# Gated attention with a routed layer on eight cores: positions ahead of the norm, mask rows in quarters, other step spacing

## The diff under test

Positions are gathered first and copied at the 14th of 18 empty steps ahead of the norm (it was behind the norm, with 12 empty steps ahead of it), and their tiles lie elsewhere. Mask rows come in four gathers of 512 columns from a mask of eight pieces a row. In a quarter, 32 partitions hold one octant of 32 rows, so that a transpose yields 128 of the chosen rows side by side, and a write to `mt_scr` has pieces of 128 numbers where it had 32. The lists for that are made by 16 more small matmuls. Mask turns stand at every fourth value turn and at empty steps 3 and 14. A round of choice has 6 empty steps, not 5; the two score turns of a key tile take a step each; ScalarE runs the side schedule 4 steps behind, not 3.

```diff
-GATHER_STEPS = 12
+GATHER_STEPS = 18
+POS_STEP = 13
+ACT_LAG = 4
-ROUND_STEPS = 5
+ROUND_STEPS = 6
-    m_in = ein("m", [2 * S, S // 2])
+    m_in = ein("m", [8 * S, S // 8])
-    th, tw, tz = ff(28, 512), ff(30, 512), fi(32, 512)
+    th, tw, tz = ff(8, 512), ff(10, 512), fi(12, 512)
@@ tensor, list of rows
+            for g in range(16):
+                m = e.matmul(b[:, 4 + g:5 + g], dig4[0:2, g * 128:(g + 1) * 128], tokhl[0:2, 2 * NT:2 * NT + 1], start=True, stop=True)
@@ tensor, sc(fp, kc), inside the loop over h
-                TURN[("sc", fp, kc)] = t.k
-                yield True
+                    TURN[("sc", fp, kc)] = t.k
+                    yield True
@@ vector, list of rows and ahead of the norm
+            for h in range(2):
+                e.tensor_scalar(selh[:, 16 * h:16 * h + 16], self_[:, 4:20], 8.0, small[:, 7 + h:8 + h], ALU.mult, ALU.add).then_inc(*c.up(sem["v_own"]))
-            for _ in range(GATHER_STEPS):
+            for n in range(GATHER_STEPS):
+                if n == POS_STEP:
+                    e.wait_ge(sem["dPO"], 16 * 4)
+                    e.tensor_copy(posf, posc).then_inc(sem["v_pos"], 1)
+                    AT["pos"] = side.now
                 yield None
@@ vector, behind the norm
-            e.wait_ge(sem["dPO"], 16 * 4)
-            e.tensor_copy(posf, posc).then_inc(sem["v_pos"], 1)
-            AT["pos"] = side.now
@@ vector, value turns
-                if n % 3 == 1 and n < 15:
-                    mask_rows(2 + n // 3)
+                if n % 4 == 1:
+                    mask_rows(2 + n // 4)
                 yield True
             for n in range(MASK_STEPS):
-                if n == 10:
-                    mask_rows(7)
+                if n in (3, 14):
+                    mask_rows(6 + n // 14)
                 yield None
@@ vector, mask_rows(n)
-            e.transpose(m2, m1).then_inc(sem["v_mt"], 1)
+            for a in range(4):
+                m = e.transpose(m2.rearrange("p (b a j) -> p a b j", a=4, b=16)[:, a, :, :], m1.rearrange("p (a b j) -> p a b j", a=4, b=16)[:, a, :, :])
+            m.then_inc(sem["v_mt"], 1)
@@ scalar
-            if i >= 3:
-                side.step(i - 3)
+            if i >= ACT_LAG:
+                side.step(i - ACT_LAG)
@@ sync
-                        e.dma_start(out=mt_scr[h * 2048:(h + 1) * 2048, k * 128 + 32 * g:k * 128 + 32 * g + 32].rearrange("(b i) q -> i b q", i=32),
-                                    in_=m2[32 * g:32 * g + 32, :].rearrange("i (b j) -> i b j", j=32)).then_inc(sem["dMT"], 16)
+                        e.dma_start(out=mt_scr[1024 * g + 512 * h:1024 * g + 512 * h + 512, k * 128:(k + 1) * 128].rearrange("(b i) q -> i b q", i=32),
+                                    in_=m2[32 * g:32 * g + 32, :].rearrange("i (b q) -> i b q", q=128)).then_inc(sem["dMT"], 16)
@@ gpsimd
+        for k in range(4):
+            gather(posc[:, k:k + 1], pos_in, k, "dPO")
         e.wait_ge(sem["dSTW"], 16)
...
-        for k in range(4):
-            gather(posc[:, k:k + 1], pos_in, k, "dPO")
@@ gather_mask
-        e.indirect_dma_start(m1, None, m_in, IndirectOffsetOnAxis(selh[:, 4 * h + k:4 * h + k + 1], 0),
-                             bounds_check=2 * S - 1, oob_is_err=False).then_inc(sem["dM1"], 16)
+        for a in range(4):
+            e.indirect_dma_start(m1[:, 512 * a:512 * a + 512], None, m_in, IndirectOffsetOnAxis(selh[:, 16 * h + 4 * k + a:16 * h + 4 * k + a + 1], 0),
+                                 bounds_check=mtop, oob_is_err=False).then_inc(sem["dM1"], 16)
```

More of the change, by code:

```diff
@@ L52, in host_constants @@
     inv64 = 10000.0 ** (-2.0 * rows_j / 64.0)
+    oct_ = (2.0 * (np.arange(128) // 32)).astype(np.float32).reshape(128, 1)
     return {
@@ L61, in host_constants @@
         "c_small": np.concatenate([np.arange(1, 129, dtype=np.float32).reshape(128, 1),
-                                   inv64.astype(np.float32).reshape(128, 1), sgn.reshape(128, 1), eps], 1),
+                                   inv64.astype(np.float32).reshape(128, 1), sgn.reshape(128, 1), eps,
+                                   oct_, oct_ + 1.0, np.where(np.arange(128) % 32 == 31, 2.0 * S, 0.0).astype(np.float32).reshape(128, 1)], 1),
         "c_tok": np.arange(S, dtype=np.int32).reshape(NT, 128).T.copy(),
@@ L72 @@
     ("c_upper", [128, 128], BF16), ("c_ones", [128, 128], BF16), ("c_kpad", [128, 64], BF16),
-    ("c_before", [32, 32], BF16), ("c_small", [128, 7], F32),
+    ("c_before", [32, 32], BF16), ("c_small", [128, 10], F32),
     ("c_tok", [128, NT], I32), ("c_tokhl", [128, 2 * NT + 1], BF16), ("c_iota", [128, KSEL], F32),
@@ L270, in build_program @@
     before = sb("before", [32, 32], BF16)
-    small = sb("small", [128, 7], F32)
+    small = sb("small", [128, 10], F32)
     tok = sb("tok", [128, NT], I32)
@@ L298, in build_program @@
     tokhl = sb("tokhl", [128, 2 * NT + 1], BF16)
-    self_ = sb("self_", [128, 4], F32)
+    self_ = sb("self_", [128, 20], F32)
     padc = sb("padc", [128, 1], F32)
     selc = sb("selc", [128, 4], I32)
-    selh = sb("selh", [128, 8], I32)
+    selh = sb("selh", [128, 32], I32)
     posc = sb("posc", [128, 4], I32)
@@ L336, in build_program @@
     digits = fb(60, KSEL)
+    dig4 = fb(8, 4 * KSEL)
     hnt = fb(0, DC * 512).rearrange("p (c t) -> p c t", c=DC)
@@ L346, in build_program @@
     hn = fb(60, D)
-    th, tw, tz = ff(28, 512), ff(30, 512), fi(32, 512)
-    tzf = ff(32, 512)
+    th, tw, tz = ff(8, 512), ff(10, 512), fi(12, 512)
+    tzf = ff(12, 512)
     fq = [fb(36 + 2 * j, 512) for j in range(2)]
@@ L543, in ffn @@
             for k in range(4):
-                m = e.matmul(b[:, k:k + 1], digits[0:2, k * 128:(k + 1) * 128], tokhl[0:2, 2 * NT:2 * NT + 1], start=True, stop=True)
+                e.matmul(b[:, k:k + 1], digits[0:2, k * 128:(k + 1) * 128], tokhl[0:2, 2 * NT:2 * NT + 1], start=True, stop=True)
+            for g in range(16):
+                m = e.matmul(b[:, 4 + g:5 + g], dig4[0:2, g * 128:(g + 1) * 128], tokhl[0:2, 2 * NT:2 * NT + 1], start=True, stop=True)
             m.then_inc(*t.up(sem["p_turn"]))
@@ L1027, in ffn @@
             e.wait_ge(sem["v_turn"], t.k)
+            e.tensor_copy(dig4[0:2, :].rearrange("p (g r j) -> p g r j", g=16, r=4),
+                          digits[0:2, :].rearrange("p (g j) -> p g j", j=32).unsqueeze(2).broadcast_to([2, 16, 4, 32])).then_inc(*c.up(sem["v_own"]))
             e.tensor_scalar(padc, kpad[:, 0:1], -2.0 * S, 2.0 * S, ALU.mult, ALU.add).then_inc(sem["v_dig"], 1)
@@ L1032, in ffn @@
             b = turn()
-            e.tensor_copy(self_, b[:, 0:4]).then_inc(*t.up(sem["v_turn"]))
+            e.tensor_copy(self_, b[:, 0:20]).then_inc(*t.up(sem["v_turn"]))
             e.wait_ge(sem["v_turn"], t.k)
@@ L1036, in ffn @@
             e.tensor_tensor(self_[:, 3:4], self_[:, 3:4], padc, ALU.add).then_inc(*c.up(sem["v_own"]))
+            e.tensor_tensor(self_[:, 19:20], self_[:, 19:20], small[:, 9:10], ALU.add).then_inc(*c.up(sem["v_own"]))
             own()
-            e.tensor_copy(selc, self_).then_inc(sem["v_idx"], 1)
+            for h in range(2):
+                e.tensor_scalar(selh[:, 16 * h:16 * h + 16], self_[:, 4:20], 8.0, small[:, 7 + h:8 + h], ALU.mult, ALU.add).then_inc(*c.up(sem["v_own"]))
+            e.tensor_copy(selc, self_[:, 0:4]).then_inc(sem["v_idx"], 1)
             yield True
-            for _ in range(GATHER_STEPS):
+            for n in range(GATHER_STEPS):
[3 more added lines that the diff above has]
+                    AT["pos"] = side.now
                 yield None
@@ L1284, in mask_rows @@
         def mask_rows(n):
-            e.wait_ge(sem["dM1"], 16 * (n + 1))
+            e.wait_ge(sem["dM1"], 64 * (n + 1))
             if n:
                 e.wait_ge(sem["dMT"], 16 * 4 * n)
-            e.transpose(m2, m1).then_inc(sem["v_mt"], 1)
+            for a in range(4):
+                m = e.transpose(m2.rearrange("p (b a j) -> p a b j", a=4, b=16)[:, a, :, :], m1.rearrange("p (a b j) -> p a b j", a=4, b=16)[:, a, :, :])
+            m.then_inc(sem["v_mt"], 1)
             AT[("mt", n)] = side.now
@@ L1543, in scalar_prog @@
                 e.activation(bt, bx, AF.Tanh, bias=nmh[:, j // 2:j // 2 + 1], scale=r1h[:, j // 2:j // 2 + 1]).then_inc(sem["a_bt"], 1)
-            if i >= 3:
-                side.step(i - 3)
-        for i in range(NS - 3, NS):
+            if i >= ACT_LAG:
+                side.step(i - ACT_LAG)
+        for i in range(NS - ACT_LAG, NS):
             side.step(i)
@@ L1638, in own, with gather @@
             e.wait_ge(*c.last)
-        def gather(out, src, k, done, top=S):
-            e.indirect_dma_start(out, None, src, IndirectOffsetOnAxis(selc[:, k:k + 1], 0), bounds_check=top - 1, oob_is_err=False).then_inc(sem[done], 16)
+        top, mtop = e.to_reg(S - 1), e.to_reg(8 * S - 1)
+        def gather(out, src, k, done):
```

(16 more changed lines are left out.)

## The computation

```python
xn = layernorm(x)                                     # x: 4 x 4096 x 1024, float32
s = attention(layernorm(xn)) + xn                     # low-rank q, k, v (512), 16 heads of 64, rope, softmax
g = silu(routed_layer(xn))
return x + s * g

def routed_layer(x):                                  # per sequence
    weights = (x @ router_w)[..., 0] + router_b[0]
    topv, topi = top_k(weights, 512)
    sel_idx = sort(topi[:, :511])                     # 511 chosen rows
    x_sel, pos_sel = x[sel_idx], position_ids[sel_idx]
    m_sel = attention_mask[sel_idx][:, sel_idx]       # of a 4096 x 4096 float32 mask
    hn = rmsnorm(x_sel, ln1)
    q, kk, v = rope(heads(hn @ wq), pos_sel), rope(heads(hn @ wk), pos_sel), heads(hn @ wv)
    a = softmax(q @ kk.T / 8 + m_sel)
    x1 = x_sel + (a @ v) @ wo
    x2 = x1 + gelu(rmsnorm(x1, ln2) @ w1) @ w2
    out = scatter(sel_idx, x2 * w_sel)
    return out + x * (1 - sel_mask)
```

## Baseline

| what | value |
|---|---|
| time of the profiled execution | 1619.44 us |
| its span, slowest core (3) | 1617.8 us |
| spans of all cores | 1592.3 to 1617.8 us |
| PE busy | 1294.2 us (80%) |
| ACT busy | 1207.0 us (75%) |
| DVE busy | 870.4 us (54%) |
| POOL busy | 136.2 us (8%) |
| DMA packets | 193580, of them 139885 under 512 B |
| chain that ended last | PE 50%, DVE 17%, ACT 11%, issue 9%, DMA 7%, SPq 3% |

### Profiler output for the unedited kernel

How to read it: one execution, slowest core, us unless ns; L and a number is a source line. 1 busy time by engine, 2 the same in 40 slices (tenths; PEclk the granted TensorE clock), 3 DMA queues, 4 the chain that set the end, 5 groups by cost and what they waited for, 6 DMA issues and landing times.

```text
span 1617.8 us, 39667 instructions; the slowest of 8 cores (1592.3 to 1617.8 us)
## 1 busy us (share of the span) xinstructions
PE 1294.2 (80%) x14099; PEld 724.9 (45%) x14099; DVE 870.4 (54%) x1825; ACT 1207.0 (75%) x1316; POOL 136.2 (8%) x162
## 2 busy tenths in 40 slices
PE   0787777873557878777888889989989989878997
PEld 0344343442334534444555555545545545544553
DVE  2678468732635356565564655664575375461334
ACT  1676576864546767676897799988988989799982
POOL 2011100031002100000002010010010000120000
PEclk9999888977778888887999999999999999999999
DMA  9533331144389532124307433452542430114567
GB/s 193 163 94 112 50 73 34 28 115 86 71 171 159 102 50 37 34 47 89 61 28 138 96 51 49 79 84 44 96 70 44 79 62 20 57 55 156 178 202 238
DMA packets 193580, 145.36 MB, mean 90 GB/s; under 512 B 139885, under 2 KB 165485, under 8 KB 191954
## 3 DMA queue, kind: packets, MB, share of 16 engines
q0 software_dynamic: 76640, 51.02, 21.0%
q1 hardware_dynamic: 114688, 88.75, 19.6%
q10 hardware_dynamic: 2064, 3.05, 0.7%
HBM read 136.76 MB, written 46.79 MB: 113 GB/s over the span
## 4 chain that ended last, share of the span: by engine, by line
PE 50%; DVE 17%; ACT 11%; issue 9%; DMA 7%; SPq 3%; another core or an unknown queue 1%; ACTq 1%; DVEq 1%; POOL 0%; POOLq 0%
PE PS L783 14%; ACT pt L1538 9%; PE PA L798 5%; PE PB L798 5%; PE PG L691 4%; PE PG L676 3%; PE PG L479 3%; PE PG L443 3%; SPq L1587 3%; PE PG L422 2%; DVE r_q L821 2%; DMA mt_scr<-FA 2%; PE PG L585 2%; PE PS L737 2%; DVE r_s L823 1%
## 5 line engine op out<-in xcount | busy, mean ns | idle before, releaser
L1538 ACT ACTIVATE pt<-PS 128x1024 bf16<-128x1024 f32 x1024 | 1013.9, 1029 | 215.2 <-PE PS L783 162.9
L783 PE MATMUL PS<-qt,kt 64*128 64x512 bf16 x2048 | 417.4, 402 | 74.1 <-ACT pt L1538 66.0
L798 PEld LDWEIGHTS PA<-vt,pt 128*128 128x128 bf16 x4096 | 247.7, 101 | 253.2 <-issue 127.7
L798 PE MATMUL PA<-vt,pt 128*128 128x65 bf16 x4096 | 303.8, 198 | 56.0 <-DVE oq L874 53.9
L798 PE MATMUL PB<-vt,pt 128*128 128x65 bf16 x4096 | 300.8, 197 | 2.1 <-issue 1.6
L798 PEld LDWEIGHTS PB<-vt,pt 128*128 128x128 bf16 x4096 | 201.7, 99 | 3.5 <-issue 1.8
L783 PEld LDWEIGHTS PS<-qt,kt 64*128 64x128 bf16 x2048 | 104.1, 93 | 147.7 <-issue 100.2
L821 DVE CAST r_q<-PG 128x512 bf16<-128x512 f32 x112 | 77.0, 688 | 145.1 <-PE PG L422 63.5
L443 PE MATMUL PG<-wv,ckv 128*128 128x128 bf16 x1024 | 83.2, 227 | 5.8 <-issue 5.2
L422 PE MATMUL PG<-ckv,wk 128*128 128x512 bf16 x256 | 80.8, 403 | 5.8 <-DVE r_q L821 2.8
L715 PE MATMUL PS<-idbf,FA 128*128 128x128 bf16 x256 | 22.3, 238 | 72.7 <-ACT FA L1502 72.6
(11 more groups left out here) (233 smaller groups left out, 1482.0 us busy)
## 6 DMA issues: line engine op xcount, KB each, us to landing
FA<-x SPq DMA_DIRECT2D x32, 512.0 KB, 3.9
bx<-x SPq DMA_DIRECT2D x32, 256.0 KB
sg_scr<-bt SPq DMA_DIRECT2D x32, 256.0 KB, 2.4
a_scr<-bx SPq DMA_DIRECT2D x32, 256.0 KB, 2.9
mt_scr<-FA SPq DMA_DIRECT2D x32, 256.0 KB
FA<-fw POOLq DMA_DIRECT2D x32, 256.0 KB, 4.8
FA<-fw POOLq DMA_DIRECT2D x8, 1024.0 KB, 9.5
FA<-sg_scr SPq DMA_DIRECT2D x16, 512.0 KB, 4.5
```

The costliest lines, as they stand in the source:

```text
L783: m = e.matmul(sb_[:, h * 512:(h + 1) * 512], kt[64 * h:64 * h + 64, p % 2, kc * 128:(kc + 1) * 128], qt[64 * h:64 * h + 64, p % 2, qb * 5 ...
L798: m = e.matmul((PA, PB)[h][:, c * 128:c * 128 + 65], pt[:, i % RING, h * 512 + c * 128:h * 512 + (c + 1) * 128], vt[:, p % 2, kc, h * VW:h ...
L1538: e.activation(pt[:, i % RING, :], s_bank(i), AF.Exp, scale=0.125).then_inc(sem["a_ex"], 1)
```

## On the chip

New time over old: 0.9873, so faster.

| | kernel before | changed kernel |
|---|---|---|
| median of 15 runs | 1628.35 us | 1606.55 us |
| ratio, 95% interval | | 0.9873, 0.9837 to 0.9908 |
| profiled execution, its span | 1619.44, 1617.8 us | 1612.08, 1610.2 us (core 2) |
| spans of all cores | 1592.3 to 1617.8 us | 1569.6 to 1610.2 us |
| PE busy, ACT busy | 1294.2, 1207.0 us | 1298.7, 1204.1 us |

The change saves 1.3%, some 20 us, which is within 2% but clear of no change. The prediction had 54 us. The ratio is over executions in which neither half of the chip ran at a lower clock, the medians are over all.

The account below looks back on a forecast made before the run. The prediction took waits that hold VectorE, then TensorE's shared banks, then the softmax of 1,024 attention steps as the bound. Terms: 62 + 12 - 20 = 54 us off the profiled 1619 us, giving 1565 us, range 1530 to 1604.

Parts of the forecast that it names:

- The side of the forecast: Whole kernel: faster by over 2% at chance 0.8, within 2% at 0.15, slower at 0.05.
- I count 62 us: Between 330 and 540 us: of three VectorE waits summing to 75.0 us, 62 us counted as gain.
- 30.8 us (positions): VectorE's wait for positions coming back through memory; starting the round trip before the norm was to cover most of it.
- 31.2 us (writes of mask rows): VectorE's wait for transposed mask rows' write; 512 B pieces and wider spacing of mask turns were to remove most.
- 13.0 us (softmax behind the gathers): Softmax time held behind gathered rows, about 13.0 us; six more steps before the first gathered row were to cover most.
- four times as many gathers: Early stretch: more gathers to issue, with work that catches up inside a wait, given as reason for 62 of 75.0 us.
- Score turns one to a step and the later tanh: 12 us: Stretch of small attention, at 1.53 us a step: score turns one to a step and later tanh estimated to give 12 us.
- TensorE waits about 20 us: Tail, at the output projection: loads behind VectorE's last row, landing about 30 us, little covered, so about 20 us lost.
- 45 added steps: 32 score steps, 7 in the rounds, 6 before the gathers: routed layer to end near step 927, not 886.

Follow-up runs that it names:

- the thin one: The changed kernel with each of its 32 mask gathers reading 64 B a row in place of 2048 B, mask left out of the computation: 1601.38 us, ratio 0.9818.

## Looking back

### Why the prediction was wrong

The forecast was 1565 us, a gain of 54 us; the change gained about 20 us (ratio 0.9873, 0.9837 to 0.9908). The side of the forecast was right, the size was not. In the forecast's own terms, by when the softmax steps start in the two profiles (there are 1,024 attention steps; means of the cores): the early stretch to step 230 gave 15 us and not 62, the middle to step 928 gave 21 us and not 12, and the tail cost 26 us and not 20. That is 10 us net in these two executions, where 54 were forecast. Of the 44 us between, 47 were lost in the early stretch and 6 in the tail, and 9 came back in the middle.

**The main cause of the small gain** is that waits were taken out of the early stretch but the chain of the routed layer under them, on which the end hangs, was not made faster, only stretched over more attention steps. Its last mask transpose comes at 523 us before and 534 us after. Its last gate rows go to memory at 1429.7 us before and 1439.5 us after, but at step 932 where it was step 891. Attention is 36 us ahead at step 928 (1429 us against 1465), and TensorE then stands still, since the output projection's weights and inputs are loaded only behind those rows: steps 928 to 935 take 32 us where they took 7, and the lead shrinks to 10 us at the end. With these loads alone put ahead, into space that is free by then, those seven steps took 19 us, and the kernel 1591.4 us where the change took 1606.6 (ratio 0.9818, 0.9749 to 0.9887, which overlaps).

**The step that failed: "I count 62 us" for the early stretch.** Three waits of 30.8 us (positions), 31.2 us (writes of mask rows) and 13.0 us (softmax behind the gathers) were summed, and all but 13 of the 75 us counted as gain. Measured at step 230 the lead is 15 us, and 17 and 21 us in two more executions of the same code up to there. The first two waits did go, to nothing; the time did not. Three things stood behind them.

- The mask rows form a chain of their own, gather, transpose, write, eight times over. With only the positions moved, step 140 came 34 us earlier, but the second and the eighth mask transpose of a core came at nearly the same times (401 and 517 us, against 398 and 518; 402 and 518 against 404 and 523 in the mean of the cores), so that 5 us were left at step 230 and 0.6% at the end (ratio 0.9941, 0.9898 to 0.9984). The wait for positions had covered work of this chain.
- The quarters cost more than they gave. They did end the wait for the writes, but with mask rows in halves again the kernel took 1590.2 us, 16 us less than the change (10 us by the ratios, whose intervals overlap), though VectorE waited 13 to 22 us for writes again. With the tail's loads early in both, halves took 1574.2 us (ratio 0.9682, 0.9641 to 0.9723) and quarters 1591.4 us (0.9818, 0.9749 to 0.9887), clear of each other, though one load of weights also came earlier in the first. A run of gathers by GpSimd goes with standstills of ScalarE and VectorE, which wait there for late semaphore updates of TensorE. The prediction took the 13.0 us of them for softmax held behind the gathered rows, which the row, a wait without a releaser, doesn't say, and expected six more steps to cover them. They grew: ScalarE's most on a core was 29.1 to 45.3 us in three executions with quarters, 16.0 us in the kernel before and 16.9 us with halves. With the same number of quarter gathers carrying 64 B a row they stayed, 23.5 to 34.1 us on four cores. That these standstills are the whole of what the quarters cost is argued, not shown: the halves also drop 16 small matmuls and some small operations, and the waits by themselves are not switched off by any run.
- The prediction took 13 us off for "four times as many gathers" and for work that catches up inside a wait. A gather takes 1.00 us of GpSimd, with the next 1.3 us behind it, for 8 KB a row as for 2 KB and for 64 B, so a half of 128 mask rows costs 5.2 us of issue in place of 1.3. By the Trainium skill (DMA: Bandwidth & Descriptors, Anatomy of one DMA) generating descriptors is a small cost of which many can be had before it shows; for one gather the trace agrees with its 1.00 us. Fourteen indirect gathers in a row took 18 us of GpSimd, and the other engines' waits fell there; that the generating of descriptors causes them isn't shown. By the Trainium skill (Perfetto Trace Analysis, DMA Instruction, SWDGE) the end of such an instruction in the profile is the end of descriptor generation, not of the transfer; the trace agrees, as 64 B rows give the same length.

**"Score turns one to a step and the later tanh: 12 us"** had the right sign and was too small. From step 230 to 928 the change gained 21 us. With the two turns joined again that stretch took 28 us longer (892 against 864 us, and 857 to 861 us in four more kernels with the turns split), so the split carries it; what the later tanh gives was not tried.

**"TensorE waits about 20 us" at the tail** was right in mechanism and a little small: 45 added steps were said to end the layer near step 927, and it ended at 932. TensorE's wait for the loads was 12.6 to 18.3 us on the cores; with what surrounds it, the lower clock among it, the stretch from step 928 to the end grew by 26 us. With the score turns joined, 32 steps fewer, the tail took 107 us where the change took 132, and the time was 1614.7 us (0.9873 to 0.9968 of before), not to be told from the change. The split's gain and the tail's wait nearly cancel.

**A side cost that showed no worth.** In the changed kernel TensorE waits 12.4 us for the last quarter of the value weights. It is real in the trace, but with that load put ahead, mask rows in halves and the tail's loads early, the kernel took 1574.2 us, where the last two by their own runs' medians would give 1606.6 - 15.2 - 16.3 = 1575.1 us, a sum good to some 12 us; at step 230 it stood at 552 us, as with halves alone (553 us), and the waits for mask writes had grown (13 to 22 us a core to 20 to 31 us).

That these 1574.2 us lie near the forecast of 1565 us bears nothing out: it is another kernel, without the quarters and with loads moved, and its early stretch gained 28 us (552 us at step 230 against 580), not 62.

What stays open: whether and how GpSimd's run of gathers holds up TensorE's semaphore updates, and why mostly on one half of the cores.

### What to carry to other kernels

Before counting a wait as a gain, ask which chain runs underneath it, and look when that chain's later stations come in the other trace: if they come at the same time, the wait was free. Added empty steps are only free while the stage they delay still ends ahead of what needs it; count them against the first step that does, with the loads behind it. Cutting one gather into four for better write pieces trades packets for issue, so look at both. A wait that the profile ties to no releaser still ends on a semaphore; look whose it is before giving it a cause.

### What the runs showed of the hardware

- In and just behind a run of indirect gathers that GpSimd issued 1.3 us apart, ScalarE stood still for up to 18.75 us at a time, waiting for a semaphore that TensorE raised 18 to 20 us after the recorded, modelled end of its matmul. Such waits befell mainly four cores of one half of the chip: cores 0 to 3 in the profiles of the kernel before, the changed one and the thin one, cores 4 to 7 in those with early tail loads, with halves, with joined turns and with positions alone. In most of these profiles the other half has VectorE waiting for the gathered rows of x instead, 19 to 36 us with the early tail loads. With halves, early tail loads and the moved weights they were 12.4 us of ScalarE at most, on either half.
- The write of the mask rows in 512 B pieces in place of 128 B pieces ended VectorE's waits for them: 13 to 22 us a core at the same spacing of the mask turns, 31.2 us on the slowest core at the closer spacing of before. Packets under 512 B went down from 139885 to 74685.
- A gather of 128 rows took 1.00 us of GpSimd and the next one started 1.3 us behind it, with 8 KB, 2 KB or 64 B a row.
- In the changed kernel's tail, core 2, the granted clock fell to 0.50 (1.2 GHz) at 1454.4 us, in a pause of TensorE of 5.67 us that ended at 1457.2 us. It was 0.50 through the standstill of 14.78 us that followed, and rose to 1.00 (2.4 GHz) at 1478.3 us, 3 us after TensorE had set in again. In the kernel before, TensorE paused less there and the clock was 1.00 from 1443 us to 1485 us.
